# A recommendation tower on one core: pairwise products of four samples in one matmul, in a shorter software pipeline

## The chip, the core and the metric

One NeuronCore of a Trainium2 chip runs the whole program; the other seven do nothing. The metric is the device time of one execution in microseconds (us). Engines are called by the names of the profile: PE (matmul), PEld (its weight loads), DVE, ACT, POOL (issues the gathers), SP (issues the other DMAs). All numbers are fp32.

## The reference, cut to what is computed

2048 samples; 26 embedding tables, rows of 64; a dense vector of 256 per sample.

```python
e = stack([tbl_f[ids[:, f]] for f in range(26)], axis=1)     # 2048 x 26 x 64
x = layer_norm(dense @ Wd.T, gd, bd)                         # 2048 x 128
y = layer_norm(einsum('bnd,ed->bne', e, Ws), gs, bs)         # 26 vectors of 128
y = einsum('bne,pn->bep', y, Wsi)                            # mixed to 32 vectors
y = swapaxes(layer_norm(y, gsi, bsi), 1, 2)                  # norm over the 32
T = concatenate([x[:, None, :], y], axis=1)                  # 33 vectors of 128
Z = einsum('bnd,bmd->bnm', T, T)                             # 33 x 33 per sample
out = layer_norm(Z[:, tril] @ Wl.T, gl, bl)[:, :384]         # 528 -> 512, 384 kept
h = relu(concatenate([out, dense], 1) @ W_top1 + b_top1)
y = relu(h @ W_top2 + b_top2) @ W_top3                       # 2048 x 1
```

## The kernel before

The samples go through in 16 **units** of 128; two units make a **super** of 256 for the dense side and the top layers. A unit is four **chunks** of 32 samples, so there are 64 chunks. One loop over **steps** `s` stands in each engine's program, written out by hand: in step `s` each stage works on chunk `s` minus its lag (lines 83 to 89), and the order of the calls inside a step (lines 489 to 535 for PE, 662 to 716 for ACT, 876 to 903 for DVE) is the order of the engine's queue. Semaphores tie the engines together.

The stages of a chunk are these, with the lag in brackets.

- POOL gathers the table rows: 26 indirect DMAs a unit, in four groups of 8, 6, 6, 6, into one of three buffers `emb` (L262). A group waits until its buffer is free (`mixed`, L257) and until PE has done `gram` of four groups earlier (`grammed`, L258).
- `turn` [2]: PE turns the rows, ACT `rows_out` copies them out (`embt`, L551). `gram` [3]: PE multiplies them with a constant matrix (L344). DVE `times_e`, `reduce_e` (L795, L802) and ACT `root_e` give the row norms, DVE `scale_e` scales the rows in place (L814) [4].
- `mix` [4]: PE, 8 records of 64 to 192 columns into `bank_u` (L358); ACT `mixed_out` copies to `us` (L561). `project` [5]: PE, two 64-row halves of the array, into two banks `bank_y` (L369).
- [6]: DVE `add_bias` puts the two banks into `tt` (L825), ACT `squares` (L566), DVE `sum_s` (L831), ACT `root_s` (L571), DVE `scale_t` (L840). `tt` has, per sample, 34 columns: x, a one, the 32 vectors.
- `products` [7]: for every sample one matmul of its own, 32 weight columns by 34 moving columns, the four samples of a group in the four 32-column strips of the array (L379). A chunk is 32 matmuls, 64 records on PE (each fp32 matmul shows as two). ACT `products_out` [8] copies the bank once to `zbig` (L578), 272 elements a partition.

Per unit, SP then moves `zbig` into `zs` by 8 DMAs (L306, L308) [11], ACT `z_rows` copies to `zr` (L584), PE `flat` [13 to 15] multiplies with the 512 columns of `wz` in three pieces, 14 records in all (L391); DVE takes statistics from the bank, PE turns the result (`turn_z`, L399), ACT `gains_z` applies gains (L627). Per super there are `dense_x`, `turn_x`, `sum_x` for x (ACT: L608, L615; `xcol`, L590) and the top layers (L414, L442, L449; ACT `relu1`, `relu2`, `store_y`). They share `bank_h` and `bank_m`. After the last chunk the last unit and the last super run alone ("drain").

One step's PE order before is: products, project, turn, flat and top pieces, x work, `turn_z`, mix, gram. Because `project` has lag 5 and `add_bias` lag 6, the add of a step works on what was projected one step earlier.

Of the kernel before, what the change touches and what calls it, by code (L numbers as in the profile page):

```python
# [64 lines left out]
PIECES = ((0, 3), (3, 5), (5, 7))  # L65
# [22 lines left out]
OPEN_AT, CLOSE_AT = 8 * LAST + 17, 8 * LAST + 21  # L88
STEPS = CLOSE_AT + 4
# [20 lines left out]
def top1_of(s, piece):  # L110
    j = sup(s, TOP1_AT[piece])
    return j if j is not None and j < LAST else None


def top2_of(s):
    if s == CLOSE_AT + 1:
        return LAST
    if s == OPEN_AT:
        return LAST - 1
    j = sup(s, TOP2_AT)  # L120
    return j if j is not None and j < LAST - 1 else None


def top3_of(s):
    if s == CLOSE_AT + 2:
        return LAST
    if s == OPEN_AT + 2:
        return LAST - 1
    j = sup(s, TOP3_AT)
    return j if j is not None and j < LAST - 1 else None  # L130


def dlrm(nc, x_in, out):
    with ExitStack() as ctx:
# [46 lines left out]
        tt = sb("tt", [P, 2, UNIT, ZC])  # L181
# [3 lines left out]
        zbig = sb("zbig", [P, 2, CZ, 32])  # L185
# [3 lines left out]
        zt = sb("zt", [P, 3, SUP])  # L189
        h1 = sb("h1", [P, 4, SUP])  # L190
        h2 = sb("h2", [P, 2, SUP])
        wx = h1[:, 0:2, :].rearrange("p c b -> p (c b)")
        zn = sb("zn", [P, KEEP])
        part = sb("part", [P, MAXD])
# [16 lines left out]
        bank_z = ps("bank_z")  # L211
        bank_h, bank_m = ps("bank_h"), ps("bank_m")
        last_banks = (bank_t, bank_u, bank_y[0], bank_y[1])
# [33 lines left out]

        block = ctx.enter_context(nc.Block())

        @block.gpsimd  # L250
        def _(pool):
            pool.wait_ge(ids_ok, 1)
            for u in range(NU):
                e = u % EB
                for c, (t0, t1) in enumerate(GROUPS):
# [3 lines left out]
                    for t in range(t0, t1):  # L259
                        for a in range(2):  # L260
                            col = 2 * TILES * u + 2 * t + a
                            pool.indirect_dma_start(  # L262
                                emb[:, e, t, D * a:D * a + D], None, x_in["tables"],
                                bass.IndirectOffsetOnAxis(ap=ids[:, col:col + 1], axis=0),
                            ).then_inc(emb_in[e][c], 16)

        @block.sync
        def _(sp):
# [29 lines left out]
            def move_products(u):  # L298

                b = u % 2  # L300
                sp.wait_ge(zc_ok, 4 * (u + 1))
                sp.wait_ge(sumcol_ok, u + 1)
                after(sp, zr_ok, u)
                for j in range(4):
                    low, high, end = PR * j, PR * j + LOW, PR * j + PR
                    sp.dma_start(zs[0:SPLIT, j], zbig[low:high, b, 0:ROW_LO * SLOTS, :]  # L306
                                 ).then_inc(zs_in[b], 16)
                    sp.dma_start(zs[SPLIT:P, j], zbig[high:end, b, 1:1 + ROW_HI * SLOTS, :]  # L308
                                 ).then_inc(zs_in[b], 16)

            for s in range(STEPS):
                u = unit(s, MOVE_AT)
                if u is not None:
                    move_products(u)
                i = top2_of(s)
                if i is not None and i + DB < NSUP:
                    load_dense(i + DB)
# [3 lines left out]
        def _(pe):  # L321
# [7 lines left out]
            def turn(u, k):  # L329
                e, (t0, t1) = u % EB, GROUPS[k]  # L330
                pe.wait_ge(emb_in[e][k], 16 * 2 * (t1 - t0) * (u // EB + 1))
                after(pe, embt_ok, 4 * u + k)
                for t in range(t0, t1):
                    mm = pe.transpose(bank_t[:, P * (t - t0):P * (t - t0) + P], emb[:, e, t, :], eye[:, :])  # L334
                mm.then_inc(turned, 1)

            def gram(u, k):
                t0, t1 = GROUPS[k]
                pe.wait_ge(embt_ok, 4 * u + k + 1)
                after(pe, t_ok, 4 * u + k + GRAM_AT - CHAIN_AT + 1)  # L340
                after(pe, scaled, 4 * u + k + GRAM_AT - SCALE_AT + 1)
# [30 lines left out]
            def products(u, h):  # L372
                pe.wait_ge(t_ok, 4 * u + h + 1)
                pe.wait_ge(xcol_ok, u + 1)
                after(pe, zc_ok, 4 * u + h)
                for g in range(2 * GRP // 4):
                    for j in range(4):
                        one = tt[:, u % 2, 2 * GRP * h + 4 * g + j, :]
                        mm = pe.matmul(bank_z[PR * j:PR * j + PR, ZC * g:ZC * g + ZC], one[:, C0:ZC], one,  # L379
                                       start=True, stop=True)  # L380
                mm.then_inc(z_done, 1)

            def flat(u, piece):
                s0, s1 = PIECES[piece]
                if piece == 0:
                    pe.wait_ge(zr_ok, u + 1)
                    after(pe, zt_ok, u)
                    if u == 0:
                        pe.wait_ge(late_v, 5)
                for s in range(s0, s1):  # L390
                    mm = pe.matmul(bank_h[:, :], zr[:, s, :], wz[:, s, :],  # L391
                                   start=(s == 0), stop=(s == SLOTS - 1))
                if s1 == SLOTS:
                    mm.then_inc(flat_done, 1)

            def turn_z(u):
                pe.wait_ge(zn_ok, u + 1)
                for c in range(3):
                    mm = pe.transpose(bank_h[:, P * c:P * c + P], zn[:, P * c:P * c + P], eye[:, :])  # L399
                mm.then_inc(znt_done, 1)  # L400

            def top1(j, piece):
                if piece == 0:
                    pe.wait_ge(zt_ok, 2 * j + 2)
                    pe.wait_ge(sx_ok, min(j + 3, NSUP))
                    after(pe, y_out, j)
                    if j == 0:
                        pe.wait_ge(ld_mlp, 32)
                if piece == 2:
                    pe.wait_ge(h1_ok, 2 * j + 1)  # L410
                for c in ((0,), (1,), (2, 3))[piece]:
                    for t in (3, 4, 0, 1, 2):
                        rhs = zt[:, t, :] if t < 3 else dense[:, j % DB, t - 3, :]
                        mm = pe.matmul(bank_m[:, SUP * (c % 2):SUP * (c % 2) + SUP],  # L414
                                       w1[:, t, P * c:P * c + P], rhs, start=(t == 3), stop=(t == 2))
                if piece > 0:
                    mm.then_inc(top1_done, 1)

            def open_last():
                pe.wait_ge(y_ok, 8 * NU)  # L420
                pe.wait_ge(u_ok, 4 * NU)
                pe.wait_ge(embt_ok, 4 * NU)
                for c in range(4):
                    for t in (3, 4):
                        pe.matmul(last_banks[c][:, 0:SUP], w1[:, t, P * c:P * c + P],
                                  dense[:, LAST % DB, t - 3, :], start=(t == 3), stop=False)

            def close_last():
                pe.wait_ge(zt_ok, NU)
                for c in range(4):  # L430
                    for t in range(3):
                        mm = pe.matmul(last_banks[c][:, 0:SUP], w1[:, t, P * c:P * c + P], zt[:, t, :],
                                       start=False, stop=(t == 2))
                    mm.then_inc(last_done, 1)

            def top2(j):
                pe.wait_ge(h1_ok, 2 * j + 2)
                pe.wait_ge(sx_ok, min(j + 4, NSUP))
                after(pe, y_out, j)
                for c in range(2):  # L440
                    for t in range(4):
                        mm = pe.matmul(bank_m[:, SUP * c:SUP * c + SUP], w2[:, t, P * c:P * c + P],  # L442
# [3 lines left out]
            def top3(j):  # L446
                pe.wait_ge(h2_ok, j + 1)
                for c in range(2):
                    mm = pe.matmul(bank_m[0:1, 0:SUP], w3c[:, c:c + 1], h2[:, c, :],  # L449
# [3 lines left out]
            def dense_x(i):  # L453

                pe.wait_ge(dense_in[i % DB], 16 * (i // DB + 1))
                after(pe, sx_ok, i)
                after(pe, h1_ok, 2 * (i - 2))
                if i == 1:
                    pe.wait_ge(late_v, 5)
                for a in range(2):  # L460
                    for c in range(2):
                        mm = pe.matmul(bank_m[:, E * a:E * a + E], dense[:, i % DB, c, P * a:P * a + P],
# [3 lines left out]
            def turn_x(i):  # L466
                pe.wait_ge(xn_ok, 2 * i + 2)
                for a in range(2):
                    mm = pe.transpose(bank_m[:, P * a:P * a + P], xb[:, a, :], eye[:, :])
                mm.then_inc(xt_done, 1)  # L470

            def sum_x(i):
                pe.wait_ge(xs_ok, i + 1)
                pe.matmul(bank_m[:, SUP:2 * SUP], ones[:, :], xs[:, :], start=True, stop=True
                          ).then_inc(sx_done, 1)

            def late(s):

                if s == 6:
                    pe.wait_ge(late_v, 2)  # L480
                    pe.wait_ge(sx_ok, 1)
                    pe.matmul(bank_h[:, :], sel[:, 0, :], part[:, :], start=True, stop=True)
                    pe.matmul(bank_m[:, :], sel[:, 1, :], part[:, :], start=True, stop=True).then_inc(late_p, 1)
                if s == 7:
                    pe.wait_ge(late_v, 4)
                    pe.matmul(bank_h[:, :], sel[:, 2, :], part[:, :], start=True, stop=True)
                    pe.matmul(bank_m[:, :], sel[:, 3, :], wx, start=True, stop=True).then_inc(late_p, 1)

            for s in range(STEPS):
                c = chunk(s, PROD_AT)  # L490
                if c:
                    products(*c)
# [3 lines left out]
                c = chunk(s, TURN_AT)  # L496
                if c:
                    turn(*c)
                if s == OPEN_AT:
                    top2(LAST - 1)  # L500
                    open_last()
# [504 lines left out]
```

## Time and profile before

| | us |
|---|---|
| median of 3 runs (lowest, highest) | 1006.38 (1000.94, 1015.03) |
| profiled execution, its own time | 1012.94 |
| its span, first to last instruction | 1011.1 |
| its mean granted PE clock | 0.767 |

PE's clock has two levels, 1.2 and 2.4 GHz; the granted clock of a stretch is 0.50 where it was all at the lower, 1.00 where all at the higher. "Idle before" an instruction is put down to what released it; "issue" is time in which the engine waited for nothing that the profile shows. A line number is that of the kernel before.

### The profile page before, as it was taken

What the parts mean: (1) busy time and instruction counts of PE and PEld (TensorE: products, weight loads), DVE (VectorE), ACT (ScalarE), POOL (GpSimd) and SP (SyncE); (2) the same over time, 40 slices, a digit from 0 to 9 for tenths busy, and PEclk for the clock granted to TensorE, in tenths of its full rate; (3) what the DMA queues carried; (4) which work ended last, traced back from release to release, by engine and by line L of the source; (5) the groups of instructions that cost most, each with busy time, mean ns of one, the idle gap of its engine ahead of it and who ended that gap; (6) DMA issues with size and microseconds to landing.
All of it is one profiled execution on the core that took longest, in us unless ns stands there. A gap on an engine that the chain in (4) does not pass through costs nothing.

```text
span 1011.1 us, 15555 instructions
## 1 busy us (share of the span) xinstructions
PE 738.9 (73%) x6347; PEld 476.9 (47%) x6347; DVE 438.8 (43%) x807; ACT 258.8 (26%) x629; POOL 394.8 (39%) x420
## 2 busy tenths in 40 slices
PE   1367656757578787686778858887877877779897
PEld 1345433433345444464445635464444545347564
DVE  3364444363533544344442554445353354345800
ACT  1022222231321322222231322223132132223521
POOL 6664444253534434434443444435253443340000
PEclk9766776786788777687766877677678777669998
DMA  8310010111101010100101011011111101010110
GB/s 281 101 25 15 15 36 17 28 21 33 19 18 29 17 40 17 35 12 17 43 16 32 16 26 34 16 31 20 40 20 22 24 17 31 15 34 2 20 19 1
DMA packets 28566, 31.65 MB, mean 31 GB/s; under 512 B 9928, under 2 KB 20944, under 8 KB 28112
## 3 DMA queue, kind: packets, MB, share of 16 engines
q0 software_dynamic: 13312, 13.66, 6.8%
q1 hardware_dynamic: 15168, 16.99, 6.5%
q8 instruction: 51, 0.84, 0.3%
q14 instruction: 19, 0.16, 0.1%
q10 hardware_dynamic: 16, 0.01, 0.0%
HBM read 23.28 MB, written 0.01 MB: 23 GB/s over the span
## 4 chain that ended last, share of the span: by engine, by line
PE 59%; issue 21%; another core or an unknown queue 8%; ACT 6%; DVE 5%; DMA 1%; SPq 0%; ACTq 0%
PE bank_y L369 13%; PE bank_h L391 10%; PE bank_z L379 9%; PE bank_m L414 8%; PE bank_u L358 7%; PE bank_t L334 4%; PE bank_m L442 3%; ACT zbig L578 2%; DVE ssum L831 1%; ACT sq L566 1%; ACT zt L627 1%; PE bank_g L344 1%; PE bank_m L449 1%; PE bank_h L399 1%
## 5 line engine op out<-in xcount | busy, mean ns | idle before, releaser
L262 POOL DMA_INDIRECT emb<-in_tables,ids x416 | 394.6, 948 | 514.7 <-PE bank_g L344 386.2
L379 PE MATMUL bank_z<-tt 128*32 128x34 f32 x4096 | 108.0, 212 | 158.1 <-issue 118.9
L561 ACT COPY us<-bank_u 128x512 f32<-128x512 f32 x64 | 37.5, 585 | 552.0 <-PE bank_u L358 472.3
L369 PE MATMUL bank_y<-us,proj 64*128 64x512 f32 x256 | 148.9, 940 | 22.8 <-issue 21.9
L379 PEld LDWEIGHTS bank_z<-tt 128*32 128x32 f32 x4096 | 76.1, 120 | 187.7 <-issue 185.7
L825 DVE TENSOR_TENSOR tt<-bank_y,biasc 128x512 f32<-128x512 f32 x128 | 81.7, 680 | 141.7 <-PE bank_y L369 74.7
L391 PE MATMUL bank_h<-wz,zr 128*128 128x512 f32 x224 | 131.0, 724 | 0.6 <-ACT zt L627 0.6
L358 PE MATMUL bank_u<-mix_w,emb 128*128 128x192 f32 (+4 forms) x512 | 97.9, 330 | 35.0 <-issue 20.5
L358 PEld LDWEIGHTS bank_u<-mix_w,emb 128*128 128x128 f32 x512 | 89.3, 211 | 54.3 <-issue 43.5
L795 DVE TENSOR_TENSOR prod<-bank_g,emb 128x512 f32<-128x512 f32 (+1 forms) x64 | 37.4, 585 | 139.9 <-PE bank_g L344 116.3
L831 DVE TENSOR_REDUCE ssum<-sq 128x32 f32<-128x1024 f32 x64 | 77.8, 1216 | 41.8 <-ACT sq L566 22.6
L840 DVE TENSOR_TENSOR tt<-tt,bank_g 128x1024 f32<-128x1024 f32 x64 | 78.1, 1220 | 2.2
L344 PE MATMUL bank_g<-gram_w,embt 128*128 128x128 f32 x416 | 72.3, 314 | 9.1 <-issue 8.7
L864 DVE BATCH_NORM_STATS2 hst<-bank_h 128x6 f32<-128x512 f32 x16 | 11.2, 699 | 147.4 <-PE bank_h L391 147.4
L369 PEld LDWEIGHTS bank_y<-us,proj 64*128 64x128 f32 x256 | 44.7, 260 | 62.1 <-issue 59.8
L391 PEld LDWEIGHTS bank_h<-wz,zr 128*128 128x128 f32 x224 | 51.4, 244 | 47.3 <-issue 46.2
L334 PEld LDWEIGHTS bank_t<-eye,emb 128*128 128x128 f32 x208 | 31.5, 191 | 89.1 <-issue 84.0
L566 ACT ACTIVATE sq<-tt 128x1024 f32<-128x1024 f32 x64 | 68.8, 1076 | 13.4 <-DVE tt L825 13.2
L344 PEld LDWEIGHTS bank_g<-gram_w,embt 128*128 128x128 f32 x416 | 63.0, 222 | 15.4 <-issue 15.1
L334 PE MATMUL bank_t<-eye,emb 128*128 128x128 f32 x208 | 53.8, 391 | 15.5 <-ACT embt L551 6.4
L414 PE MATMUL bank_m<-zt,w 128*128 128x256 f32 x168 | 51.7, 444 | 2.9 <-issue 2.5
L414 PEld LDWEIGHTS bank_m<-zt,w 128*128 128x128 f32 x168 | 39.6, 236 | 12.2 <-issue 4.3
(107 smaller groups left out, 578.9 us busy)
## 6 DMA issues: line engine op xcount, KB each, us to landing
emb<-in_tables,ids POOLq DMA_INDIRECT x416
zs<-zbig SPq DMA_DIRECT2D x64, 70.0 KB
zs<-zbig SPq DMA_DIRECT2D x64, 42.0 KB
dense<-in_dense SPq DMA_DIRECT2D x8, 256.0 KB
wfull<-in_wfull SPq DMA_DIRECT2D x1, 2048.0 KB
wz<-in_wrows SPq DMA_DIRECT2D x1, 1792.0 KB
w<-in_w SPq DMA_DIRECT2D x1, 1280.0 KB
w<-in_w SPq DMA_DIRECT2D x1, 512.0 KB
```

What stands on the lines that cost most here:

```text
L262: pool.indirect_dma_start(emb[:, e, t, D * a:D * a + D], None, x_in["tables"], bass.IndirectOffsetOnAxis(ap=ids[:, col:col + 1], axis=0),) ...
L334: mm = pe.transpose(bank_t[:, P * (t - t0):P * (t - t0) + P], emb[:, e, t, :], eye[:, :])
L344: mm = pe.matmul(bank_g[:, o:o + P], embt[:, k % 2, o:o + P], gram_w[:, :], start=True, stop=True)
L358: mm = pe.matmul(bank_u[:, o:o + PR * cnt], emb[:, e, t, :], mix_w[:, t, :, :].rearrange("p s v -> p (s v)")[:, w0:w0 + PR * cnt], start=( ...
L369: mm = pe.matmul(bank_y[a][:, :], proj[q, :], us[q, h % 2, :], start=True, stop=True)
L379: mm = pe.matmul(bank_z[PR * j:PR * j + PR, ZC * g:ZC * g + ZC], one[:, C0:ZC], one, start=True, stop=True)
L391: mm = pe.matmul(bank_h[:, :], zr[:, s, :], wz[:, s, :], start=(s == 0), stop=(s == SLOTS - 1))
L414: mm = pe.matmul(bank_m[:, SUP * (c % 2):SUP * (c % 2) + SUP], w1[:, t, P * c:P * c + P], rhs, start=(t == 3), stop=(t == 2))
L566: A(sq[:, :, :], tt[:, u % 2, 2 * GRP * h:2 * GRP * h + 2 * GRP, C0:ZC], ACT.Square).then_inc(sq_ok, 1)
L825: TT(tt[:, u % 2, q0:q0 + GRP, C0:ZC], bank_y[a][:, :].rearrange("p (q v) -> p q v", v=PR), biasc[:, :].unsqueeze(1).broadcast_to([P, GRP, ...
L831: dve.tensor_reduce(ssum[:, h % 2, :], sq[:, :, :], AX.X, ALU.add).then_inc(ssum_ok, 1)
L840: TT(y, y, srs.unsqueeze(2).broadcast_to([P, 2 * GRP, PR]), ALU.mult).then_inc(t_ok, 1)
```

## The change

1. **Products.** `tt` is laid out by groups of four samples, `[32, 34, 4]`. One matmul takes a group: its 128 weight columns are the 32 vectors of four samples, its moving side the 136 columns of the same four. All 16 sample pairs come out, of which four are used. A chunk is 8 matmuls in rounds of 3, 3 and 2, which alternate between two banks `bank_z`; ACT copies each round out by itself and picks the four used blocks.
2. **Lags.** The eight chunk lags go from 2, 3, 4, 4, 5, 6, 7, 8 to 1, 2, 2, 2, 3, 3, 4, 4; the unit and super stages follow. `project` and `add_bias` now work on the same chunk in one step, as do `gram`, `scale_e` and `mix`. PE's order in a step: project, gram, `turn_z`, `turn_x`, `sum_x`, top3, three rounds of products, last-super pieces, flat (whole), top1, top2, `dense_x`, mix, turn.
3. **Banks.** `bank_m` is gone (its place is the second `bank_z`). `bank_h` serves flat, top1, top2, `dense_x` and the late weight products; turned z, turned x, the sum of x and top3 go through `bank_t`.
4. **Gathers** drop the wait for `grammed`; only that for the free buffer stays.
5. **Drain.** The last super's top layers run in two halves of 128 samples, and half of the last unit's 8 moves are issued by ACT.

```diff
-TURN_AT, GRAM_AT, SCALE_AT, MIX_AT, PROJ_AT, CHAIN_AT, PROD_AT, ZOUT_AT = 2, 3, 4, 4, 5, 6, 7, 8
-XCOL_AT, MOVE_AT, FLAT_AT, TURNZ_AT, GAINZ_AT = 6, 11, 13, 16, 17
-DENSEX_AT, TURNX_AT, SUMX_AT = 1, 2, 3
-TOP1_AT, TOP2_AT, TOP3_AT = (22, 23, 24), 28, 29
+QUADS = ((0, 3), (3, 6), (6, 8))
+TURN_AT, GRAM_AT, SCALE_AT, MIX_AT, PROJ_AT, CHAIN_AT, PROD_AT, ZOUT_AT = 1, 2, 2, 2, 3, 3, 4, 4
+XCOL_AT, SUMCOL_AT, MOVE_AT, FLAT_AT, TURNZ_AT = 2, 3, 8, 9, 11
+TOP1_AT, TOP2_AT, TOP3_AT = (16, 19), 20, 21
...
-        tt = sb("tt", [P, 2, UNIT, ZC])
+        tt = sb("tt", [P, 2, UNIT // 4, ZC, 4])
-        zbig = sb("zbig", [P, 2, CZ, 32])
+        zbig = sb("zbig", [P, 2, 4, CZ, 32])
...
                     after(pool, mixed, 4 * (u - EB) + min(c + 2, 4))
-                    after(pool, grammed, 4 * u + c - 3)
...
-            def products(u, h):
...
+            def products(u, h, i):
+                if i == 0:
+                    pe.wait_ge(t_ok, 4 * u + h + 1)
+                    pe.wait_ge(xcol_ok, u + 1)
+                at = 3 * (4 * u + h) + i
+                after(pe, zc_ok, at - 1)
+                q0, q1 = QUADS[i]
+                for q in range(q0, q1):
+                    o = 4 * ZC * (q - q0)
+                    quad = tt[:, u % 2, 8 * h + q, :, :].rearrange("p c j -> p (c j)")
+                    mm = pe.matmul(bank_z[at % 2][:, o:o + 4 * ZC], quad[:, 4 * C0:4 * ZC], quad,
+                                   start=True, stop=True)
+                mm.then_inc(z_done, 1)
...
-                A(sq[:, :, :], tt[:, u % 2, 2 * GRP * h:2 * GRP * h + 2 * GRP, C0:ZC], ACT.Square
-                  ).then_inc(sq_ok, 1)
+                A(sq[:, :, :].rearrange("p (q j) v -> p q v j", j=4),
+                  tt[:, u % 2, 8 * h:8 * h + 8, C0:ZC, :], ACT.Square).then_inc(sq_ok, 1)
...
+                act.copy(zbig[:, u % 2, :, C0:CZ, g0:g0 + q1 - q0],
+                         bank_z[at % 2][:, 0:4 * ZC * (q1 - q0)].rearrange("p (g c j) -> p j c g", j=4, c=ZC)
+                         ).then_inc(zc_ok, 1)
```

ACT's order in step `s` is now, with the chunk that it serves:

```python
mixed_out(s - 3); rows_out(s - 2); products_out(s - 5, round 2)
relu1; relu2; root_h; root_x                   # of the step before
products_out(s - 4, round 0); products_out(s - 4, round 1)
gains_z; gains_x; sum_x_out; store_y           # in the steps that have them
squares(s - 3); root_e(s - 2); root_s(s - 3)
xcol; place_sum_x; z_rows                      # z_rows(u) in step 4u + 9, that of flat(u)
```

DVE keeps its order: statistics, `add_bias`, `norm_h` or `norm_x`, `times_e`, `reduce_e`, `sum_s`, `scale_e`, `scale_t`; the late weight work comes first in its step.

## Rows read from the trace of the kernel before

**Rows 1.** The page's part 1: busy time, share of the span, instructions of each engine.
```profile
PE 738.9 (73%) x6347; PEld 476.9 (47%) x6347; DVE 438.8 (43%) x807; ACT 258.8 (26%) x629; POOL 394.8 (39%) x420
```

**Rows 2.** The page's part 5: products on PE; busy, mean ns, idle before, releaser.
```profile
L379 PE MATMUL bank_z<-tt 128*32 128x34 f32 x4096 | 108.0, 212 | 158.1 <-issue 118.9
```

**Rows 3.** Timeline, one products group and the gathers under it: start, us, engine, line.
```profile
526.69 0.61 PE L379 MATMUL bank_z<-tt 128*32 128x34 f32 x47 [0.36 <-ACT zbig L578]
...
527.10 0.94 POOL L262 DMA_INDIRECT emb<-in_tables,ids  x1 [8.61 <-PE bank_g L344]
...
527.69 0.27 PE L379 MATMUL bank_z<-tt 128*32 128x34 f32 x4 [0.40 <-issue]
...
528.45 0.28 PE L379 MATMUL bank_z<-tt 128*32 128x34 f32 x5 [0.49 <-issue]
```

**Rows 4.** Windows: us, busy PE, PEld, DVE, ACT, POOL, then granted clock, DMA share, GB/s.
```profile
526.70:530.30 3.60, 1.78 (x64) 1.26 (x65) 2.62 (x6) 2.06 (x7) 2.59 (x3) 0.86 0.14 25
867.50:880.50 13.00, 9.46 (x75) 4.85 (x76) 5.38 (x10) 3.39 (x9) 5.65 (x6) 0.50 0.08 16
915.00:960.00 45.00, 40.81 (x564) 27.42 (x566) 34.45 (x58) 22.52 (x53) 0.00 (x0) 1.00 0.07 12
64.76:959.86 895.10, 670.78 (x6043) 427.78 (x6042) 406.31 (x729) 238.36 (x581) 351.25 (x373) 0.76 0.12 24
```

**Rows 5.** Timeline near the end of the steady part, after the last gather.
```profile
934.75 1.28 DVE L825 TENSOR_TENSOR tt<-bank_y,biasc 128x512 f32<-128x512 f32 x2
934.91 0.74 PEld L344 LDWEIGHTS bank_g<-gram_w,embt 128*128 128x128 f32 x6 [0.36 <-issue]
...
935.77 0.77 PE L379 MATMUL bank_z<-tt 128*32 128x34 f32 x64
...
936.47 1.13 PE L369 MATMUL bank_y<-us,proj 64*128 64x512 f32 x4
...
937.20 1.21 DVE L831 TENSOR_REDUCE ssum<-sq 128x32 f32<-128x1024 f32 x1
...
939.35 1.26 PE L358 MATMUL bank_u<-mix_w,emb 128*128 128x96 f32 x8
...
940.65 0.59 ACT L561 COPY us<-bank_u 128x512 f32<-128x512 f32 x1 [0.85 <-PE bank_u L358]
```

**Rows 6.** Groups by line on ACT, shapes kept apart: busy, mean ns, idle before.
```profile
L566 ACT ACTIVATE sq<-tt 128x1024 f32<-128x1024 f32 x64 | 68.8, 1076 | 13.4 <-DVE tt L825 13.2
...
L578 ACT COPY zbig<-bank_z 128x272 f32<-128x272 f32 x64 | 25.0, 391 | 1.5 <-PE bank_z L379 1.5
...
L571 ACT ACTIVATE sstd<-ssum,epsc 128x32 f32<-128x32 f32 x64 | 20.6, 321 | 68.8 <-issue 41.5 <-DVE ssum L831 27.2
...
L627 ACT ACTIVATE zt<-bank_h,vecs 128x128 f32<-128x128 f32 x48 | 18.7, 469 | 5.6 <-PE bank_h L399 5.6
...
L590 ACT COPY tt<-xs 128x128 f32<-128x128 f32 x16 | 6.7, 421 | 0.0
...
L608 ACT ACTIVATE xs<-bank_m,vecs 128x256 f32<-128x256 f32 x8 | 6.6, 828 | 5.1 <-issue 5.0
```

**Rows 7.** Groups by line: the gathers, and the copy of the rows that were moved.
```profile
L262 POOL DMA_INDIRECT emb<-in_tables,ids x416 | 394.6, 948 | 514.7 <-PE bank_g L344 386.2 <-issue 109.6 <-remote 15.1
...
L584 ACT COPY zr<-zs 128x896 f32<-128x896 f32 x16 | 14.7, 922 | 0.0
```

**Rows 8.** Timeline: the last unit's flat products.
```profile
983.89 6.17 PE L391 MATMUL bank_h<-wz,zr 128*128 128x512 f32 x14
```

**Rows 9.** Timeline, PE in the window from 867.5 of rows 4.
```profile
873.55 3.34 PE L369 MATMUL bank_y<-us,proj 64*128 64x512 f32 x4
...
877.52 3.98 PE L391 MATMUL bank_h<-wz,zr 128*128 128x512 f32 x5
```

**Rows 10.** Timeline, PE at the start: the first mix and the first products.
```profile
44.30 2.47 PE L358 MATMUL bank_u<-mix_w,emb 128*128 128x160 f32 x8 [6.91 <-DVE emb L814]
...
64.76 0.43 PE L379 MATMUL bank_z<-tt 128*32 128x34 f32 x20
```

More of the change, by code:

```diff
@@ L107, in sup, with x_of, top_of, half_of @@
     return c // 8 if c >= 0 and c % 8 == 0 and c // 8 < NSUP else None
-def top1_of(s, piece):
-    j = sup(s, TOP1_AT[piece])
-    return j if j is not None and j < LAST else None
[L115 to L130, printed above, removed]
+def x_of(s, part):
+    if s == (0, 2, 3)[part]:
+        return 0
+    i = sup(s, (-2, 0, 1)[part])
+    return i if i else None
+def top_of(s, lag):
+    j = sup(s, lag)
+    return j if j is not None and j < LAST else None
+def half_of(s, steps):
+    return steps.index(s) if s in steps else None
 def dlrm(nc, x_in, out):
@@ L495, in _ @@
                     project(*c)
[L496 removed]
+                c = chunk(s, GRAM_AT)
                 if c:
[L498 to L501, printed above, removed]
[L502 to L525 removed]
+                    gram(*c)
                 u = unit(s, TURNZ_AT)
@@ L528, in _ @@
                     turn_z(u)
+                i = x_of(s, 1)
+                if i is not None:
+                    turn_x(i, s)
+                i = x_of(s, 2)
+                if i is not None:
+                    sum_x(i, s)
+                j = top_of(s, TOP3_AT)
+                if j is not None:
+                    top3(j)
+                pd = chunk(s, PROD_AT)
+                if pd:
+                    products(*pd, 0)
+                    products(*pd, 1)
+                    products(*pd, 2)
+                a = half_of(s, LAST1_AT)
+                if a is not None:
+                    last1(a)
+                if s == TAIL + 5:
+                    open_last()
+                u = unit(s, FLAT_AT)
+                if u is not None:
+                    flat(u)
+                for pair in range(2):
+                    j = top_of(s, TOP1_AT[pair])
+                    if j is not None:
+                        top1(j, pair)
+                j = top_of(s, TOP2_AT)
+                if j is not None:
+                    top2(j)
+                i = x_of(s, 0)
+                if i is not None:
+                    dense_x(i)
+                a = half_of(s, LAST2_AT)
+                if a is not None:
+                    last2(a)
+                a = half_of(s, LAST3_AT)
+                if a is not None:
+                    last3(a)
                 c = chunk(s, MIX_AT)
@@ L594, in place_sum_x @@
                 after(act, zs_in[u % 2], 8 * 16 * (u // 2))
-                for j in range(4):
-                    rows = slice(PR * j, PR * j + PR)
-                    ins = act.copy(zbig[rows, u % 2, 0, :], xsum[rows, u % 2, j, :])
-                ins.then_inc(sumcol_ok, 1)
+                act.copy(zbig[:, u % 2, :, 0, :], xsum[:, u % 2, :, :]).then_inc(sumcol_ok, 1)
             def root_x(i):
```

438 lines of the change are left out of this document (245 added, 193 removed).

## The prediction

> **What bounds the kernel now.** I read the page first. PE is the busiest engine, but not full: 73% of the span, with DVE at 43% and ACT at 26% [rows 1]. Next I read the group of products, because it has most of PE's records: 4096 of 6347. They keep PE busy for 108 us, and PE sits idle ahead of them for another 158 us, 119 us of it put down to "issue", a wait for nothing that the profile shows [rows 2]. The timeline shows what that is. 47 records go out in 0.61 us, then 4 or 5 at a time with a pause between, one such burst every 0.76 us (527.69 to 528.45), from the moment that POOL takes up its gathers at 527.10 [rows 3]. PE is short of instructions there, not of data. After the last gather the same 64 records take 0.77 us without a pause [rows 5]. So a chunk's products cost 0.8 us when fed and 3.6 us when starved (526.7 to 530.3, with PE busy 1.78 us of it) [rows 4].
>
> The windows then tell what starvation costs besides. From the first products to the last, 64.76 to 959.86, 63 steps take 895.1 us, 14.2 us each, at a granted clock of 0.76. A stretch that begins with starved products ran wholly at the lower level (0.50); the stretch without gathers, where PE was busy 40.8 of 45 us, ran wholly at the higher (1.00) [rows 4]. PE paces most of the steady part, by starvation and by a clock that falls behind it.
>
> **Products and instructions.** 4096 records become 1024 and PE's records 3275, half of 6347. At the full clock six weight loads of 128 columns with their matmuls of 128 take 0.74 us, 0.125 each [rows 5]; flat's 14 records of 512 columns take 6.17 us, 0.44 each, or 0.86 ns a column [rows 8]. A record of 136 columns then costs 0.132 us and a chunk of 16 records 2.1 us. Bounds: 1.9 us (columns alone), and 3.1 us (four times the 0.77 of today's four strips). I take 2.1, because gram has the same form. Unstarved, this is dearer than today's 0.77 us; the gain is starvation (3.6 us) only.
>
> The Trainium skill, "TensorEngine Tiling (Array Packing)", section "Theoretical Speedup", speaks against this edit: an operand of at most 32 columns can run up to four times as fast in four strips of the array. The trace agrees as far as 12 ns a record goes (0.77 us over 64). By that rule the full array would need 3.1 us a chunk; what this would make of the sum is a rival below.
>
> **The new loop.** Today a step's add works on what was projected one step before, so PE, ACT and DVE overlap across steps. Now project, add, squares, sum, `scale_e`, mix and the copy to `us` follow each other inside a step, and the next project waits for that copy. I walk it at the full clock. Hop from `us` to project 0.1 (estimate). Project 1.1; gram, 6.5 records, 0.81; rounds 0 and 1, 12 records, 1.58; the last record's own length 0.2. Copies and squares stand in one queue, and squares comes behind the copies of both rounds: by then the add (1.28 behind project) is done, and the second copy ends last.
>
> A copy: 272 elements took 391 ns, 512 took 590 [rows 5, 6], 0.83 ns an element, so 408 elements take 0.50. But the new copies write runs of three, squares writes single elements 128 bytes apart, and today both write longer runs. Two rows price single writes: L590 writes 128 elements 136 bytes apart in 421 ns where the slope gives 271, so 1.15 ns more an element; L608 writes 256, 16 bytes apart, in 828 where L627's 469 for 128 leads to 575, so 1.0 more [rows 6]. For squares I take 1.05: 1.076 becomes 2.15 us (bounds 1.08 and 2.25). For a copy I take 0.65 (bounds 0.50 and 0.95), nearer to the runs of eight of L578, which pay nothing. Then sum to `us`, as one piece from 937.20 to 941.24, 4.04 us, with 0.07 to its start [rows 5].
>
> Together: 0.1 + 1.1 + 0.81 + 1.58 + 0.2 + 0.65 + 2.15 + 0.07 + 4.04 = **10.7 us a plain step**. DVE's 406 us over 63 steps, 6.4 a step [rows 4], stay below it; DVE's strided read of `bank_y` is not in any row, but add has 1.5 us of slack before squares.
>
> On top come the steps with guests. *Flat* waits for `z_rows`, which is last in ACT's queue of the same step: sum 1.21, root 0.32, `z_rows` 0.92, three hops of 0.05: flat begins 2.6 us after the sum did, holds PE for 6.0, and mix stands behind it, where it began 2.15 after the sum otherwise [rows 5 to 8]. That is 6.45 us, 15 times: 97. `turn_z` before the rounds and its three gains before squares add 0.4 + 1.17 (18.7 us over 48 [rows 6]), 14 times: 22. Turned x (gains 0.83), its sum and top3 do the same, about 1.2 each, 20 times: 24. Top1, top2 and `dense_x` cost nothing: they stand between the rounds and mix, where PE would idle for 4.4 us; top1's 20 records of 256 columns, at 0.86 ns a column, are 4.4 us. If `scale_e` came 1 us sooner they would cost that.
>
> 63 x 10.7 = 674, and 674 + 97 + 22 + 24 = **817 us at the full clock**, against 895.
>
> **Clock.** PE idles 4.4 us in a plain step and as long before flat; today pauses of that size stand ahead of stretches at 0.50, while idling below 10% kept 1.00 [rows 4]. I expect a fall in each of 29 plain steps without a top-layer guest and before each flat. In the lower level project took 3.34 instead of 1.13 (with pauses in it), and flat's five records 3.98, 0.80 each instead of 0.44 [rows 5, 8, 9]. I charge a plain step the doubling of mix, 1.1 (bounds 0, clock kept, and 4.6, mix, project, gram and rounds all doubled), and flat five records, 1.8: 29 x 1.1 + 15 x 1.8 = **59**.
>
> **Gathers** run ahead unpaced; 416 at 948 ns and a pause of 0.3 [rows 3, 7] are 520 us in all, below the 876 of the steady part, so they hide. They lie under the rounds more often than today, but a step now has some 100 PE instructions, not 200.
>
> **Start and drain.** First mix 44.30, first products 64.76, three steps later [rows 10]. Now it is two steps, one with the late weight work ahead of the add: 62 (bounds 55 and 70). After the last products today's flat waits from 959.86 to 983.89 behind another super's top layers, then 27 us to the end [rows 4, 8]. Now about 9 to flat, and the halved layers save some 4: **32 instead of 51** (bounds 28 and 40).
>
> 62 + 817 + 59 + 32 = 970 us of span. The profiled run's span was 1011.1 and its time 1012.94, so 972, 4% less; it lies 0.7% above the median of the runs, 1006.4, and so the same ratio gives **966**.
>
> **Rivals.**
> - *Scatter costs nothing.* Squares at 1.08: 63 x 1.07 = 67 less, 899. For it: copies that read strided lose nothing (L578); against it: both rows with single writes. The Trainium skill, "Advanced Engine Details and Errata", section "SBUF Cachelines", names 16-byte lines of which at least two accesses should hit the same one; by it squares pays, and copies only where a run of three straddles a line. The trace agrees for single writes (L590, L608); no row here has runs of three.
> - *Clock held*, as in 915 to 960: 59 less, 907. Against: there PE idled 0.9 us in 10, here 4 in 11.
> - *Clock stays low from the gap to the end of the rounds* (the other side): mix, project, gram and rounds all doubled, 4.6 instead of 1.1 in 29 steps: 101 more, 1067. It passes 1006 once a gap costs 2.5 us. For it: project's 3.34 us at 0.50 [rows 9].
> - *Four strips were worth four* (the rule above): 12 of 16 records at 3.1 a chunk, 0.75 more in 63 steps, 1013. Against: gram's 0.125.
> - *Starvation stays*, so the change doesn't do what it says: 5 records in 0.76 us are 0.152 each, 0.02 more on 18 records a step, 0.37 x 63 = 23, 989.
>
> **How the numbers follow.** Forecast 0.40 (930 to 1005), scatter free 0.15, clock held 0.13, clock low 0.20, strips 0.06, starved 0.06. Within 2% is about what a measurement of this kernel cannot tell from no change, here 986 to 1027. Faster: 0.25 of the forecast's 0.40 and the two fast rivals, 0.53. Same: the forecast's other 0.15, strips and starved, 0.27. Slower: clock low, 0.20. The range leaves out the ends of the two outer rivals: 885 to 1045.
>
> **What would show it.** Right: products of 16 records a chunk near 2.1 us with no pauses; squares near 2.1 us; steps of 10.7 with PE idle some 4 us before mix, released by `scale_e`; flat released by `z_rows`; clock near 0.85. Wrong: squares at 1.1; PE still waiting for "issue" in the rounds; steps paced by DVE at 6.5, or clock below 0.75.

## The result and the profile after

The changed kernel takes 1131.98 us (median of 10 runs, 1123.47 to 1142.66), the kernel before 1007.72 beside it: a ratio of 1.1245, 95% interval 1.1198 to 1.1291. The forecast was 966, with a range of 885 to 1045. The profiled execution took 1136.94 us.

| us of the profiled execution | before | forecast | changed |
|---|---|---|---|
| start to first products | 64.8 | 62 | 118.2 |
| 63 steps, first products to last | 895.1 (14.2 each) | 876 (13.9) | 976.6 (15.5) |
| last products to end | 51.3 | 32 | 40.3 |
| span | 1011.1 | 970 | 1135.1 |

The page of the changed kernel: part 1, PE and POOL of part 2 (40 slices of 28 us, busy tenths), and groups of part 5.

```profile
PE 728.7 (64%) x3335; PEld 523.0 (46%) x3335; DVE 441.5 (39%) x807; ACT 368.3 (32%) x715; POOL 395.5 (35%) x420
...
PE   2111665667666667686667757686567667777788
...
POOL 6774534334323434443334334334323430000000
...
L264 POOL DMA_INDIRECT emb<-in_tables,ids x416 | 395.3, 950 | 535.5 <-PE bank_u L364 414.7
L364 PE MATMUL bank_u<-mix_w,emb 128*128 128x192 f32 (+4 forms) x512 | 121.2, 398 | 203.9 <-issue 110.1
L403 PE MATMUL bank_h<-wz,zr 128*128 128x512 f32 x224 | 131.4, 751 | 78.2 <-ACT zr L644 78.2
...
L389 PE MATMUL bank_z<-tt 128*128 128x136 f32 x1024 | 149.2, 298 | 10.6 <-issue 4.7
...
L621 ACT ACTIVATE sq<-tt 128x1024 f32<-128x1024 f32 x64 | 125.8, 1965 | 2.4 <-ACT yrow L746 2.0
```

Part 1 answers to [rows 1]: half the records on PE, yet it is busy for a smaller share. The products (L389) have lost their starvation, 10.6 us of idle time where [rows 2] had 158.1, and squares cost 1965 ns where [rows 6] had 1076; both were forecast. Not forecast: in slices 2 to 4 PE does next to nothing while POOL works, and PE waits 110 us ahead of mix (L364) for "issue", nothing that the profile shows.

Windows of the changed kernel: the steady part, which answers to the last of [rows 4], and 50 us of the start (us, then busy PE, PEld, DVE, ACT, POOL, clock, DMA share, GB/s).

```profile
118.22:1094.79 976.57, 672.51 (x3074) 479.65 (x3073) 411.08 (x736) 347.28 (x667) 316.63 (x335) 0.82 0.09 20
50.00:100.00 50.00, 4.58 (x12) 2.29 (x12) 1.78 (x5) 1.07 (x2) 37.81 (x40) 0.50 0.14 26
```

From 50 to 100 us all the engines that compute stand nearly still, and only POOL works. The timeline of the changed kernel's start, all engines, shows what each stands before.

```profile
22.23 2.08 PE L350 MATMUL bank_g<-gram_w,embt 128*128 128x128 f32 x8 [0.99 <-issue]
...
36.35 0.69 DVE L891 TENSOR_TENSOR prod<-bank_g,emb 128x512 f32<-128x512 f32 x1 [15.90 <-remote]
...
43.04 0.69 DVE L910 TENSOR_TENSOR emb<-emb,bank_g 128x512 f32<-128x512 f32 x1
...
43.88 2.47 PE L364 MATMUL bank_u<-mix_w,emb 128*128 128x160 f32 x8 [19.14 <-issue]
...
64.35 0.59 ACT L616 COPY us<-bank_u 128x512 f32<-128x512 f32 x1 [21.27 <-remote]
...
64.98 2.08 PE L375 MATMUL bank_y<-us,proj 64*128 64x512 f32 x4 [18.00 <-issue]
...
83.25 1.29 DVE L921 TENSOR_TENSOR tt<-bank_y,biasc 128x512 f32<-128x512 f32 x2 [32.75 <-remote]
...
102.55 0.94 POOL L264 DMA_INDIRECT emb<-in_tables,ids  x1 [0.30 <-issue]
...
106.34 0.37 ACT L674 COPY xsum<-bank_t 128x256 f32<-128x256 f32 x1 [33.82 <-remote]
```

Read it in pairs. DVE's scaling ends at 43.73 and PE's mix starts 0.15 us later; ACT's copy to `us` ends at 64.94 and PE's project starts 0.04 later. What PE hands on is late: its gram ends at 24.31 and DVE takes it at 36.35, 12.0 us later; its mix ends at 46.35 and ACT takes it at 64.35, 18.0 later; its project ends at 67.06 and DVE takes it at 83.25, 16.2 later. All this while POOL issues 78 gathers without a break from 4.33 to 103.49; the first products follow at 118.22. The 110 us of "issue" ahead of mix are therefore no slowness of PE: in the trace all 64 mixes start within 0.15 us of the last thing that they need (DVE's scaling, the copy that frees the bank, PE's own work before). What they need comes late.

The trace also holds most of the increments of the semaphores ("signals" below) with their times. For each I took the time since the (modelled) end of the last instruction that raises this semaphore; "late" is more than 0.5 us. A run of gathers is a stretch with gaps under 0.6 us. Signals due up to 0.3 us ahead of its first gather are counted with it: 34 of the 129 and 4 of the 80 below, none of them late.

```
                      DVE and ACT, in   PE, due in the first   PE, due later in a run or up
                      it or 1 us after  4 us of a run          to 1 us behind it
changed kernel        0 of 353 late     0 of 129 late          102 of 141 late, median 2.95 us
kernel before         0 of 585          75 of 80, 7.75 us      89 of 95, 3.51 us
```

Of the three engines it is PE's signals alone. In the steady part one such step looks thus, in the changed kernel's timeline:

```profile
413.40 2.50 PE L364 MATMUL bank_u<-mix_w,emb 128*128 128x160 f32 x8 [3.32 <-issue]
...
418.30 0.95 POOL L264 DMA_INDIRECT emb<-in_tables,ids  x1 [0.30 <-issue]
...
421.68 0.59 ACT L616 COPY us<-bank_u 128x512 f32<-128x512 f32 x1 [8.63 <-remote]
```

Mix is done at 415.90; its copy begins 5.8 us later, 2.4 us after the last gather of the run ended.

### The profile page after: what moved, and what is told of

It reads as the page before. It is cut to its first block, busy times and chain, and to the rows that moved or that the text cites. A ratio compares the mean times of both kernels' runs of the same rounds, so it can differ in the third digit from the quotient of the medians.

```text
span 1135.1 us, 9611 instructions
## 1 busy us (share of the span) xinstructions
PE 728.7 (64%) x3335; PEld 523.0 (46%) x3335; DVE 441.5 (39%) x807; ACT 368.3 (32%) x715; POOL 395.5 (35%) x420
## 4 chain that ended last, share of the span: by engine, by line
PE 50%; issue 18%; ACT 15%; DVE 9%; another core or an unknown queue 7%; DMA 1%; POOL 1%; ACTq 0%; SPq 0%
PE bank_h L403 12%; PE bank_u L364 9%; PE bank_z L389 9%; ACT sq L621 8%; PE bank_y L375 8%; DVE ssum L928 6%; PE bank_g L350 6%; ACT us L616 2%; ACT zt L686 2%; DVE emb L910 1%; PE bank_t L340 1%; ACT zr L644 1%; PE bank_h L426 1%; ACT zbig L637 1%
## 5 line engine op out<-in xcount | busy, mean ns | idle before, releaser
L364 PE MATMUL bank_u<-mix_w,emb 128*128 128x192 f32 (+4 forms) x512 | 121.2, 398 | 203.9 <-issue 110.1
L364 PEld LDWEIGHTS bank_u<-mix_w,emb 128*128 128x128 f32 x512 | 110.0, 257 | 225.1 <-issue 122.1
L403 PE MATMUL bank_h<-wz,zr 128*128 128x512 f32 x224 | 131.4, 751 | 78.2 <-ACT zr L644 78.2
L637 ACT COPY zbig<-bank_z 128x408 f32<-128x408 f32 (+1 forms) x192 | 97.7, 509 | 229.0 <-PE bank_z L389 152.0
L389 PE MATMUL bank_z<-tt 128*128 128x136 f32 x1024 | 149.2, 298 | 10.6 <-issue 4.7
L375 PE MATMUL bank_y<-us,proj 64*128 64x512 f32 x256 | 95.2, 829 | 82.8 <-ACT us L616 51.6
L389 PEld LDWEIGHTS bank_z<-tt 128*128 128x128 f32 x1024 | 137.2, 202 | 21.1 <-issue 9.2
L621 ACT ACTIVATE sq<-tt 128x1024 f32<-128x1024 f32 x64 | 125.8, 1965 | 2.4 <-ACT yrow L746 2.0
L403 PEld LDWEIGHTS bank_h<-wz,zr 128*128 128x128 f32 x224 | 53.1, 245 | 146.4 <-ACT zr L644 81.2
L375 PEld LDWEIGHTS bank_y<-us,proj 64*128 64x128 f32 x256 | 25.2, 241 | 107.2 <-ACT us L616 69.9
L626 ACT ACTIVATE sstd<-ssum,epsc 128x32 f32<-128x32 f32 x64 | 20.6, 321 | 82.0 <-DVE ssum L928 74.3
L426 PE MATMUL bank_h<-zt,w 128*128 128x256 f32 x168 | 40.8, 379 | 0.0
```

The source lines that it names most:

```text
L364: mm = pe.matmul(bank_u[:, o:o + PR * cnt], emb[:, e, t, :], mix_w[:, t, :, :].rearrange("p s v -> p (s v)")[:, w0:w0 + PR * cnt], start=( ...
L375: mm = pe.matmul(bank_y[a][:, :], proj[q, :], us[q, h % 2, :], start=True, stop=True)
L389: mm = pe.matmul(bank_z[at % 2][:, o:o + 4 * ZC], quad[:, 4 * C0:4 * ZC], quad, start=True, stop=True)
L403: mm = pe.matmul(bank_h[:, :], zr[:, s, :], wz[:, s, :], start=(s == 0), stop=(s == SLOTS - 1))
L621: A(sq[:, :, :].rearrange("p (q j) v -> p q v j", j=4), tt[:, u % 2, 8 * h:8 * h + 8, C0:ZC, :], ACT.Square).then_inc(sq_ok, 1)
L637: act.copy(zbig[:, u % 2, :, C0:CZ, g0:g0 + q1 - q0], bank_z[at % 2][:, 0:4 * ZC * (q1 - q0)].rearrange("p (g c j) -> p j c g", j=4, c=ZC) ...
```

## The experiments

**Theory A**: while POOL issues gathers, what PE signals reaches the others late; the wait for `grammed`, which the change takes away, made the pauses in which the signals caught up. **Theory B**: the shortened loop is the loss (squares, flat waiting for its rows, clock), and the gathers hide as forecast. Not all runs were on one chip: beside `paced_start` and the three runs whose names begin with `paced_rows` the kernel before took 978 us, beside `paced_scaled` and the two whose names begin with `rows_copy` 979, beside the others 1007 to 1016. Across these groups the ratios count; beside `paced_start` and the `paced_rows` runs the kernel before took anything from 961.65 to 985.66, so that the intervals of these ratios are wide. `paced_start`, `no_gathers` and the three runs with plain copies (`direct`, `direct_busy`, `rows_copy_direct`) were timed once.

**The wait, put back and taken out alone** (`paced`, `before_unpaced`). By its count the wait is for the gram of four chunks earlier.

```diff
                     after(pool, mixed, 4 * (u - EB) + min(c + 2, 4))
+                    after(pool, grammed, 4 * u + c - 3)
```

> The changed kernel with the gathers' wait for the gram put back: each chunk's gathers again wait until the gram of three chunks earlier is done. Theory A (while POOL issues gathers, what PE signals reaches the other engines late; the removed wait was a pause in which the signals caught up): first products at 60 to 75 us instead of 118.2, and the time falls by at least the 50 us of the start, to 1040 to 1085 us; below 1040 if the steady steps also gain. Theory B (the shortened loop itself is the loss: longer squares, flat steps waiting for the rows, a lower clock; the gathers hide): 1120 to 1140 us, first products still near 118.

Measured: 995.3 us, ratio 0.9868 (0.9805 to 0.9932); first products at 68.4, 14.10 us a step. This is theory A, and not the start alone: the steps gain 1.4 us each.

In the kernel before, the same line is taken out.

> The kernel before with that one wait taken out and nothing else. Theory A: first products at 110 to 125 us instead of 64.8, POOL issuing without a break until then, and 1040 to 1075 us in all (its longer lags hide later delays better). Theory B: the gathers hide, 1000 to 1012 us, no difference.

Measured: 1120.33 us, ratio 1.1108 (1.103 to 1.1185); first products at 123.2, 15.0 us a step. Theory A, but above the 1040 to 1075 expected: the old lags hide less than thought. The one line costs 11% in the old kernel and 14% (1.1245 over 0.9868) in the new; all the rest of the change together gains 1.3% (0.7 to 2.0).

**Gathers left out, replaced, imitated** (`no_gathers`, `direct`, `direct_busy`).

```diff
-            for u in range(NU):
+            for u in range(EB):
...
-                pe.wait_ge(emb_in[e][k], 16 * 2 * (t1 - t0) * (u // EB + 1))
+                pe.wait_ge(emb_in[e][k], 16 * 2 * (t1 - t0))
```

> The changed kernel with the gathers of the first three units only; from the fourth unit on the buffers keep the rows that they hold (so most rows of the tables are left out of the result), and every other instruction stays. Theory A: the start stays at 118 us, then a step costs 11.5 to 13.5 us as the eight steps after the last gather did (107.9 us for eight), and the whole 880 to 1010 us. Theory B: 15 us a step and more stay, 1100 to 1140 us.

Measured: 1014.99 us; first products at 123.1, then 13.50 us a step (63 steps in 850.4 us). The steps are as A has them, the sum 5 us above its bound.

```diff
-                                pool.indirect_dma_start(
-                                    emb[:, e, t, D * a:D * a + D], None, x_in["tables"],
-                                    bass.IndirectOffsetOnAxis(ap=ids[:, col:col + 1], axis=0),
+                                pool.dma_start(
+                                    emb[:, e, t, D * a:D * a + D], x_in["tables"][P * col:P * col + P, :]
                                 ).then_inc(emb_in[e][c], 16)
```

> The changed kernel with each gather replaced by a plain copy of the same size from consecutive rows of the table into the same place, issued by POOL with the same wait and the same semaphore (which rows are drawn is left out). Theory A with POOL's gather instruction as the cause: first products at 60 to 80 us, 11.5 to 13.5 us a step, 850 to 960 us. Theory A with the landing of the rows as the cause (packets and their increments of semaphores): the same lateness of PE's signals, 1090 to 1140 us. Theory B: the start may gain, the steps stay at 15 us, 1070 to 1140 us.

Measured: 939.11 us; first products at 47.5, 13.49 a step, none of PE's 547 recorded signals late. The page's part 3 of this run and then of the changed kernel: the copies go by the same queue with as many packets (packets, MB, share of 16 engines).

```profile
q0 software_dynamic: 13312, 13.66, 5.1%
```

```profile
q0 software_dynamic: 13312, 13.66, 6.3%
```

So packets and increments of the landing rows are as such not the cause. The timeline of this run, the mix of another unit's first chunk, as the one shown above is:

```profile
572.06 2.50 PE L363 MATMUL bank_u<-mix_w,emb 128*128 128x160 f32 x8 [3.99 <-DVE emb L909]
...
574.60 0.58 ACT L615 COPY us<-bank_u 128x512 f32<-128x512 f32 x1 [2.89 <-PE bank_u L363]
```

Mix ends at 574.56 and the copy begins 0.04 us later, not 5.8.

```diff
+                                for r in range(2):
+                                    after(pool, junk_ok, 2 * (2 * (TILES * u + t) + a) + r)
+                                    pool.memset(junk[:, :], 0.0).then_inc(junk_ok, 1)
```

> The changed kernel with plain copies in place of the gathers (as in the run with direct copies, 939 us), and after each copy two clearings of a small buffer on POOL, so that POOL is at work about as long as with the gathers (1.0 to 1.4 us for each of 416 in place of 0.54). If POOL being at work is what holds PE's signals: first products again near 118 us and 15 us a step, 1080 to 1150 us. If it is the gather instruction itself: 935 to 960 us, PE's signals at once.

Measured: 937.54 us, no signal of PE late. Groups on POOL in this run (busy us, mean ns | idle before):

```profile
L271 POOL MEMSET junk<- 128x256 f32 x832 | 268.0, 322 | 23.9
L266 POOL DMA_DIRECT2D emb<-in_tables x416 | 222.4, 535 | 248.5 <-PE bank_u L368 240.9 <-DVE ids L832 3.9 <-issue 3.7
```

By its page POOL is busy for 466.6 us here, 395.5 with the gathers, yet the time is that of the run before. What is left is the gather itself. The plain copies also read rows that lie together in the table, the gathers rows from anywhere in it; no run tells this apart from the instruction.

**Start or steps** (`paced_start`): the line put back under `if u < EB:`.

> The changed kernel with the wait for the gram put back for the gathers of the first three units only; later ones wait for room alone, as the change has it. The traces split the loss into a start 50 us later and 63 steps 1.4 us longer (15.50 against 14.10, 88 us). Theory A (both come from gathers that are not held back): first products at 65 to 72 us, 15.2 to 15.6 us a step, 1070 to 1095 us. Rival (a bad start puts the gathers out of phase for good, the steps need no pacing): 14.1 us a step, 990 to 1005 us.

Measured: 1104.99 us, above the 1070 to 1095 expected, and 1.129 of the 978 beside it, no better than the changed kernel's 1.1245; first products at 67.0. When the wait ends, POOL runs 72 us without a break, and two steps take 29.9 and 61.6 us: the jam of the start once more, only later. The other 61 steps take 14.8. Theory A, with a cost that I had not put in.

**Same lead, another phase** (`paced_scaled`).

```diff
-                    after(pool, grammed, 4 * u + c - 3)
+                    after(pool, scaled, 4 * u + c - 3)
```

> The paced kernel with the gathers released by DVE's scaling instead of PE's gram, of the same chunk count: the lead stays at about three chunks, but a run of 8.1 us of gathers now begins as the mix begins, some 8 us later in the step. In the traces so far signals that PE owes in the first 3 us of a run come at once and later ones only about 1.7 to 2 us after its last gather. If that is the rule, the signals of the project (some 3.5 us into the run), of the gram and of the rounds are late in place of the mix's: 14 to 15.5 us a step, 1040 to 1110 us. If only the lead counts (not more than three chunks ahead, a pause in each step): 985 to 1005 us as paced.

Measured: 1052.92 us, ratio 1.0797 (1.0735 to 1.0859), 15.02 us a step, as by the rule: where in the step a run of gathers begins decides, not the lead alone. Nor do the rows come too late by the later release: PE's turn waits for them once in the whole trace, 3.1 us. The rule's 3 us are too few: due within 5 us of a run's start, 0 of 124 signals of PE were late here, later in a run 71 of 106.

**Towards a better kernel** (`paced_rows`, `paced_rows_copy`, `paced_rows_copy_flat_sq`, all with the wait put back).

```diff
+                u = unit(s - 1, MOVE_AT)
+                if u is not None:
+                    z_rows(u)
                 c = chunk(s, ZOUT_AT)
                 if c:
                     products_out(*c, 0)
                     products_out(*c, 1)
...
-                u = unit(s - 1, MOVE_AT)
-                if u is not None:
-                    z_rows(u)
```

> The paced kernel with ACT's copy of the moved rows (z_rows) taken from the end of the flat step to the place ahead of the first copies of the products; the rows have landed some 15 us before it runs today (519.8 against 535.39). If the flat steps (19.4 and 20.5 us beside 11 to 13) are long because the flat product waits for that copy, it now lies under squares, sums and scaling, and a flat step loses 5 to 8 us: 15 times that is 75 to 120 us, 875 to 920 us in all. If the gathers take the room back (8.1 us of POOL a step, and PE's signals late where mix ends inside them), half of it or less is left: 935 to 970 us. If the flat is long for its own 14 matmuls: no change, 990 to 1000 us.

Measured: 884.46 us, ratio 0.9153 (0.8993 to 0.9312), 12.32 us a step; flat steps now take 12.1. Of 1007 us the step from 0.9868 to 0.9153 is 72 (50 to 95 by the ends of the two intervals), just under the lower end for a hidden flat. The flat group of the paced kernel, then of this one:

```profile
L404 PE MATMUL bank_h<-wz,zr 128*128 128x512 f32 x224 | 130.9, 748 | 71.6 <-issue 57.9 <-ACT zr L645 13.7
```

```profile
L404 PE MATMUL bank_h<-wz,zr 128*128 128x512 f32 x224 | 98.7, 592 | 0.0
```

The wait is gone, and flat runs at the higher clock: granted 1.00 in all 16 units, where 15 of the 16 had 0.67 to 0.81 in the paced kernel.

```diff
                     products_out(*c, 0)
-                    products_out(*c, 1)
...
                     squares(*c)
+                c = chunk(s, ZOUT_AT)
+                if c:
+                    products_out(*c, 1)
```

> The same with the squares put ahead of the second copy of the products in ACT's order (that copy, 0.64 us, stood between the add and the squares in every step, and it needs PE's signal of the second round, which the squares do not). A plain step loses 0.65 us: 41 us less than the run without it, more where the signal of the second round was late. If the step is bound by the gathers by now: no more than 15 us.

Measured: 867.53 us, ratio 0.8951 (0.8695 to 0.9207), 12.05 us a step; one of the four times was 1488.46 us, unexplained and left out of the ratio. 17 us less over 63 steps is near what was expected of a step bound by the gathers.

```diff
-                A(sq[:, :, :].rearrange("p (q j) v -> p q v j", j=4),
+                A(sq[:, :, :].rearrange("p (q j) v -> p q (j v)", j=4).rearrange("p q (v j) -> p q v j", j=4),
...
-                dve.tensor_reduce(ssum[:, h % 2, :], sq[:, :, :], AX.X, ALU.add).then_inc(ssum_ok, 1)
+                dve.tensor_reduce(ssum[:, h % 2, :].rearrange("p (q j) -> p q j", j=4), sq[:, :, :].rearrange("p (q j) v -> p q (j v)", j=4).rearrange("p q (v j) -> p q j v", j=4), AX.X, ALU.add).then_inc(ssum_ok, 1)
```

> The same with the squares written in the order in which they are read, so that the write is contiguous and the sum over the 32 values reads with a stride of four instead. If the scattered write is what makes the squares 1965 ns instead of 1076, they fall to 1000 to 1100 ns, and 63 steps lose 0.9 us each, 45 to 57 us, as long as the strided sum stays at 1.22 us; if the read of the turned layout costs the same, the squares stay at 1.9 to 2.0 us.

Measured: 863.52 us, ratio 0.8956 (0.8751 to 0.9161), no gain. The sum and the squares in the groups of the run without this edit, then of this one:

```profile
L622 ACT ACTIVATE sq<-tt 128x1024 f32<-128x1024 f32 x64 | 127.8, 1996 | 2.4 <-ACT yrow L747 2.4
...
L931 DVE TENSOR_REDUCE ssum<-sq 128x32 f32<-128x1024 f32 x64 | 78.1, 1220 | 121.7 <-ACT sq L622 70.9 <-issue 50.8
```

```profile
L931 DVE TENSOR_REDUCE ssum<-sq 128x32 f32<-128x1024 f32 x64 | 126.1, 1971 | 66.1 <-ACT sq L622 49.3 <-issue 16.8
...
L622 ACT ACTIVATE sq<-tt 128x1024 f32<-128x1024 f32 x64 | 68.0, 1063 | 2.5 <-ACT yrow L747 2.0 <-issue 0.3 <-DVE tt L924 0.2
```

The scattered write did cost 933 ns, and the strided read costs 751 on the next engine: the price of the turned layout moved from ACT to DVE.

**What the gathers still cost** (`rows_copy_projected`, `rows_copy_direct`, both on the kernel with the second copy behind squares).

```diff
-                    after(pool, grammed, 4 * u + c - 3)
+                    after(pool, projected, 4 * u + c - 4)
```

> The paced kernel with the early copy of the rows and the squares ahead of the second copy, its gathers released by the project, which PE does just before the gram of the same step, in place of the gram: the run begins about 1.2 us earlier and ends that much earlier before the mix's signal, while the signals of the rounds come at 2.5 to 3.5 us of the run. By the same rule the copies of the mixed sums (kept waiting 70.8 us in that run by signals of PE) wait up to 1 us a step less, if the rounds still get through: 825 to 860 us against 867. If the rounds' signals are held, round 2 and with it the mix is late: 900 to 960 us. If phase does not matter: 860 to 872.

Measured: 878.55 us, ratio 0.8977 (0.8931 to 0.9022), 12.30 us a step, outside all three ranges: the expectation failed. The two groups of copies that wait for PE's signals, first in the kernel that this run starts from, then in this run:

```profile
L638 ACT COPY zbig<-bank_z 128x408 f32<-128x408 f32 (+1 forms) x192 | 100.9, 525 | 164.9 <-PE bank_z L390 161.1 <-issue 3.8
L617 ACT COPY us<-bank_u 128x512 f32<-128x512 f32 x64 | 37.5, 586 | 215.1 <-PE bank_u L365 118.5 <-remote 70.8 <-issue 25.7
```

```profile
L638 ACT COPY zbig<-bank_z 128x408 f32<-128x408 f32 (+1 forms) x192 | 100.4, 523 | 188.9 <-PE bank_z L390 111.0 <-remote 62.8 <-issue 15.1
...
L617 ACT COPY us<-bank_u 128x512 f32<-128x512 f32 x64 | 37.5, 586 | 210.7 <-PE bank_u L365 152.7 <-remote 37.2 <-issue 20.8
```

The copy to `us` waits 37.2 us for "remote" instead of 70.8, but the copies of the products now wait 62.8 so, where they had none. And the rule itself fails here: counted as in the table above, 31 of the 180 signals of PE due in the first 4 us of a run were late, 14 of 56 even of those due up to 0.5 us after its start.

The last run takes the gathers out as in the run with direct copies.

> The same kernel (early copy of the rows, squares ahead of the second copy, wait for the gram) with the gathers replaced by plain copies as in the run with direct copies: what the gathers still cost is the difference. Theory A: no signal of PE is late any more, plain steps of 10 to 10.5 us, 750 to 800 us. Theory B, gathers that hide once they are paced: 850 to 870 us.

Measured: 783.59 us; first products at 45.7, 11.05 us a step against 12.05. Even with the wait put back, the gathers still cost one us a step and 22 us at the start.

## Why the prediction was wrong, and where it was right

**The step that failed** is "Gathers run ahead unpaced ... so they hide". It weighed POOL's 520 us against the 876 of the steady part and looked only at what gathers do to PE's supply of instructions. What they cost is told by the runs with direct copies: 15.50 against 13.49 us a step, 126.5 us. With it fell **the start**, which took a gather for something that waits for nobody and keeps nobody waiting: 118.2 instead of 62.

The account of the span, 1135.1 us against 970: start 56 too short; gathers in the steps 126.5 taken for nothing; the loop itself 26 too dear (876 forecast, 850.1 with direct copies); drain 8 too short (40.3 for 32). 56 + 126.5 - 26 + 8 = 165, all of the miss.

**The loop was priced well in sum.** Products: 2.18 us a chunk (median) for 2.1, with no starvation; the rival of the four strips asked for 3.1. Squares 1.97 for 2.15, the first two copies 0.50 and 0.63 for 0.65. With direct copies eight steps repeat, 11.0, 19.4, 11.5, 11.0, 11.0, 20.5, 11.7, 13.1: the six without flat average 11.6, for 12.3 (10.7, with the other guests and the clock spread over 48 steps); the two with flat 20.0, for 18.95 (10.7, 6.45 and 1.8). The two errors partly offset each other. The clock was granted at 0.86 there, for 0.85. In the stretch of [rows 9], though, there is no pause of the 4.4 us on which the forecast of the clock leant: none of PE's is longer than 1.2 us, there are many short ones. Flat was released by `z_rows`, as foretold (78.2 us, L403 above); that this wait could be had for nothing by moving one copy up its queue, the prediction did not ask.

**The rivals.** None had this mechanism. "Clock stays low" stood on the right side for a wrong reason: the clock was 0.82 in the steady part, near the 0.85 expected, and the time lay above its 1067. "Starvation stays" looked in the right place and asked for the wrong thing, records instead of signals. "Scatter costs nothing" was wrong on the write; where the layout was turned back, the read paid.

**What the trace of before had shown.** Its first gram ends at 30.45 and DVE takes it at 41.26:

```profile
28.54 1.91 PE L344 MATMUL bank_g<-gram_w,embt 128*128 128x128 f32 x8
...
41.26 0.69 DVE L795 TENSOR_TENSOR prod<-bank_g,emb 128x512 f32<-128x512 f32 x1 [20.89 <-remote]
```

And 164 of the 175 signals of PE in the table's two last columns are late. How much of that the longer lags hid there no run tells: the kernel before was not run with plain copies. I read the pauses in the products [rows 3] as a shortage of instructions and did not ask when PE's results were taken up by others; whether those pauses have the same cause stays open too. A wait that only paces seemed free to drop; it kept the gathers in short runs and set their place among the signals.

## What to carry to other kernels

Where a wait on an engine that is off the critical path looks like mere pacing, measure before it goes what that engine does to the others while it runs: pair each engine's end with its consumer's start, inside such stretches and outside them. With indirect gathers on POOL, hold them back, keep their runs short (the unbroken ones of 99 and 72 us were the dearest), and try where in the step a run begins: released by gram the same lead gave a ratio of 0.9868, by the scaling 1.0797. No rule found here foretells the best place. A copy at the end of a queue whose data landed long ago (here some 15 us) is the cheapest thing to move: it made the flat product vanish under the squares.

## What was not expected of the hardware

While POOL issued indirect gathers, increments of semaphores by PE came late, those of DVE and ACT never; plain copies through the same queue and clearings on POOL did nothing of the kind. Within about 4 us of a run's start they came at once in the changed kernel, later ones often only when the run was over (in the median 1.66 us after its last gather in the kernel before, 1.61 in the paced one); in the changed kernel's longer runs half of them came while it lasted, in the one of 99 us one every 6 to 22 us. In the kernel before they were late from a run's first microsecond (75 of 80), in the same kernel without the wait not (0 of 75), and with the release by `project` some were again (14 of 56): why, no run tells. Nor do the runs tell whether PE's last results or only its increments are held: the end of a matmul is modelled. The Trainium skill, "Perfetto Trace Analysis", section "Summary: the profiler window per engine type", says the same of TensorE: its reported end is an estimate, and the travel of the semaphore is hidden. The Trainium skill, "SBUF — State Buffer", section "Who interferes with whom", has a single rule, that only the port pair shared by DVE and GpSimd makes engines wait for each other; by it PE would not feel the gathers. PE's own records bear that out (16 products in 2.18 us beside gathers as without), its signals do not.

A write by ACT at a stride of 128 bytes cost 933 ns more over 1024 values of 4 bytes than one without a gap, a read by DVE at a stride of 16 bytes 751 ns more.
